# Second layer of a four-layer attention kernel: the query projection moves ahead of the four transposition units of TensorE's step

## The chip, the cores and the metric

The kernel runs on one core of one Trainium2 chip. The metric is the device time of one execution in microseconds (us). TensorE (PE in the profile) multiplies matrices, VectorE (DVE), ScalarE (ACT) and GpSimd (POOL) work on rows of 128 partitions, and SyncE (SP) issues the transfers.

## The reference, cut to what matters

Four layers run one after the other on `x` (16 sequences of 256 tokens, 128 features). Each normalises `x` and adds the outputs of an attention and of a feed-forward block. The change is in the second layer:

```
xn = layernorm(x)
q, k, v = split(xn @ w_qkv)                  # 16 heads of 64
scores  = where(mask, q @ k.T / 8, -inf)     # local + global + causal mask, 256 x 256 per head
out     = (softmax(scores) @ v) @ w_out
for e in 8 experts:                          # gates: the top 2 of sigmoid(xn @ gate_w.T) + bias
    acc += square(relu((xn * gate_e) @ w_up[e].T)) @ w_down[e].T
x = x + out + acc
```

## The kernel before, in words

The second layer (`second_layer`, from L1132) goes over the tokens in 8 passes of 512 tokens (two sequences), and in each pass over 8 pairs of heads. That makes N = 64 pieces of work. Each engine has a program of its own, a loop over s from -1 to 67, written out by hand, and the engines meet only through semaphores (`past(engine, count, n)` is a wait until a count has come to n). The work is a pipeline over s: in step s TensorE computes the scores of piece s-1, turns the softmax weights of piece s-2, and multiplies the turned weights of piece s-3 with the values. Wide products are made of three matmuls each, since the operands are held as a rounded part and its rest (names with `hi` and `lo`).

TensorE's order in one ordinary step (L1355 to L1389) is:

- `scores(s-1)`, L1270: 16 matmuls that use half of the array's rows (64x128 in the trace), into the four banks PS[0] to PS[3];
- `weighted(s-3)`, L1283: 16 matmuls that use half of its columns (128x64), into the bank HEADS_OUT;
- `turned(s-2, 0)` and `turned(s-2, 1)`, L1300: three transposes of 128x128 each, of a unit (one sequence and head) of softmax weights, into PS[u], L1305;
- `project("q", s)`, L1252: three matmuls of 512 columns, L1257 to L1259, into one bank of a ring of two;
- `turned(s-2, 2)` and `turned(s-2, 3)`;
- in one step of eight `logits`, L1240 (four tiny matmuls for the experts' gates);
- `project("k", s)`, the same three lines;
- `output(s-3)`, L1308: three matmuls, L1316 to L1318, of the heads of piece s-3 into the sum ACC;
- `up(2(s-2))`, L1320, in some steps `gates_turned`, `turn` or `turned_back`, then `down(s-3)`, L1330, `up(2(s-2)+1)` and `values(s+1)`, L1261.

`output` waits (L1314) for the count `s_or`, which VectorE raises when it has formed the rest of the heads in `heads_rest` (L1549, L1552):

```
def heads_rest(g):
    past(dve, s_ot, g + 1)
    past(dve, o_f, g - 1)
    dve.tensor_tensor(ot_lo[g % 2], HEADS_OUT[:, :], ot_hi[g % 2].bitcast(F32), ALU.subtract).then_inc(s_or.s, 1)
```

VectorE's order in a step (L1564 to L1601) is `maxima(s-1, 0..3)` (L1527, L1528), `turned_out(s-2, 0)` (the copy of a turned unit out of its bank, L1537, which waits for that unit's transposes), `sums(s-1, 0)` (a reciprocal, L1532), `turned_out(s-2, 1)`, `heads_rest(s-3)`, `turned_out(s-2, 2)` and `(s-2, 3)`, `sums(s-1, 1)`, in three steps of eight a part of `gates` (L1513 to L1515 and others), `gated(2(s-2))` (L1546, which waits for `up` and frees its ring bank), in some steps parts of the normalisation, and `gated(2(s-2)+1)`.

ScalarE's order (L1446 to L1473) is the exponentials of units 0 and 1 (L1395, L1396), `heads_out(s-3)` (L1401), the exponentials of unit 2, the copy of the projected queries (`projected`, L1415), those of unit 3, the copy of the projected keys, and the squares and values. GpSimd multiplies the softmax weights with the reciprocals (`weights`, L1613, behind `sums`) and squares the experts' rows (`squared`, L1619, L1622, behind `gated` and `down`). SyncE only loads gates and weights (L1649 and others). The banks of the ring are handed round in the order of a list `ITEMS` (L1171), in which the queries already stand ahead of the gates' logits and the keys.

The last layer (`last_layer`, from L2121) has the same attention pipeline with other line numbers: `weighted` L2240 and L2244, `turned` L2253, `heads_rest` L2407, its copy L2402, `output` L2265 to L2267. It isn't touched.

Of the kernel before, what the change touches and what calls it, by code (L numbers as in the profile page):

```python
# [76 lines left out]
def past(eng, count, n):  # L77

    if n > 0:
        eng.wait_ge(count.s, count.base + n)  # L80


def program(nc, ins, out):
# [3 lines left out]
    with ctx:  # L87
# [1041 lines left out]
        UNITS = 4  # L1129
        ended = {}  # L1130

        def second_layer():  # L1132

            L, N = W["l1"], N16
# [91 lines left out]
            def pe_(pe):  # L1226
# [6 lines left out]
                def turn(i):  # L1233
                    to = ring("t", i)
                    past(pe, ln_x, i + 1)
                    for t in range(4):
                        mm = pe.transpose(to[:, t * 128:(t + 1) * 128], xnc[:, t, :], ident)
                    mm.then_inc(r_full.s, 1)

                def logits(i):  # L1240
                    to = ring("g", i)
                    taken(pe, "t", i)
                    for t in range(4):
                        mm = pe.matmul(to[:, t * E1:(t + 1) * E1], xnT[:, t * 128:(t + 1) * 128], L["gw"], start=True, stop=True, skip_group_check=True)
                    mm.then_inc(r_full.s, 1)

                def gates_turned(i):
                    to = ring("w", i)
                    past(pe, g_w, i + 1)
                    pe.transpose(to[0:4 * E1, 0:128], wt.rearrange("p t e -> p (t e)"), ident).then_inc(r_full.s, 1)  # L1250

                def project(kind, g):  # L1252
                    to, n = ring(kind, g), "qk".index(kind)
                    i, j = divmod(g, PAIRS)
                    x, xr, ws = x_hi[i % 2], x_lo[i % 2], slice(j * 128, (j + 1) * 128)
                    past(pe, xs_s, i + 1)
                    pe.matmul(to, qk_hi1[:, n, ws], x, start=True, stop=False)  # L1257
                    pe.matmul(to, qk_hi1[:, n, ws], xr, start=False, stop=False)
                    pe.matmul(to, qk_lo1[:, n, ws], x, start=False, stop=True).then_inc(r_full.s, 1)  # L1259
# [10 lines left out]
                def scores(g):  # L1270
                    taken(pe, "k", g)
                    for p in range(2):
                        past(pe, s_te, UNITS * (g - 2) + 2 * p + 2)
                        at = p * 256
                        for n in range(2):
                            r = slice(64 * n, 64 * n + 64)
                            pe.matmul(PS[2 * p + n][:, Q0], qs[r, at:at + 128], ks[r, at:at + 128], start=True, stop=True, skip_group_check=True)  # L1277
                        for n in range(2):
                            r = slice(64 * n, 64 * n + 64)
                            pe.matmul(PS[2 * p + n][:, Q1], qs[r, at + 128:at + 256], ks[r, at:at + 256], start=True, stop=True,  # L1280
                                      skip_group_check=True).then_inc(s_f.s, 1)

                def weighted(g):  # L1283
                    i, j = divmod(g, PAIRS)
                    past(pe, s_te, UNITS * (g + 1))
                    taken(pe, "v", i * PAIRS + j // 4 * 4 + 3)
                    past(pe, s_or, g)
                    v, at = v_sb[j // 4], j % 4 * 128
                    for p in range(2):
                        for n in range(2):  # L1290
                            r, h = slice(64 * n, 64 * n + 64), slice(at + n * HD, at + (n + 1) * HD)
                            pe.matmul(HEADS_OUT[r, p * 256:(p + 1) * 256], v[:, 2 * p, h], pt[2 * p + n][:, 0:256], start=True, stop=False,  # L1292
                                      skip_group_check=True)
                        for n in range(2):
                            r, h = slice(64 * n, 64 * n + 64), slice(at + n * HD, at + (n + 1) * HD)
                            mm = pe.matmul(HEADS_OUT[r, p * 256 + 128:(p + 1) * 256], v[:, 2 * p + 1, h], pt[2 * p + n][:, 256:384], start=False, stop=True,
                                           skip_group_check=True)
                    mm.then_inc(s_pv.s, 1)

                def turned(g, u):  # L1300
                    past(pe, s_nm, UNITS * g + u + 1)
                    if g + 1 < N:
                        past(pe, s_mx, UNITS * (g + 1) + u + 1)
                    for c, to in ((2, 0), (0, 1), (1, 2)):
                        mm = pe.transpose(PS[u][:, to * 128:(to + 1) * 128], pr[g % 2][u][:, c * 128:(c + 1) * 128], ident)  # L1305
                    mm.then_inc(s_t.s, 1)

                def output(g):  # L1308
                    i, j = divmod(g, PAIRS)
                    if j == 0:  # L1310
                        past(pe, y_s, i)
                    if g == 0:
                        pe.wait_ge(outs_rest, 2)
                    past(pe, s_or, g + 1)  # L1314
                    hi, lo = wout_hi1[j // 4][:, j % 4 * 128:(j % 4 + 1) * 128], wout_lo1[:, j * 128:(j + 1) * 128]
                    pe.matmul(ACC[:, :], hi, ot_hi[g % 2], start=(j == 0), stop=False, skip_group_check=True)  # L1316
                    pe.matmul(ACC[:, :], hi, ot_lo[g % 2], start=False, stop=False, skip_group_check=True)
                    pe.matmul(ACC[:, :], lo, ot_hi[g % 2], start=False, stop=False, skip_group_check=True).then_inc(o_f.s, 1)  # L1318

                def up(u):  # L1320
                    g, c = divmod(u, 2)
                    i, e = divmod(g, PAIRS)
                    to, ws = ring("u", u), slice(e * HID1 + c * 128, e * HID1 + (c + 1) * 128)
                    if u == 0:
                        pe.wait_ge(weights_rest, 2)
                    pe.matmul(to, up_hi1[:, ws], x_hi[i % 2], start=True, stop=False)
                    pe.matmul(to, up_hi1[:, ws], x_lo[i % 2], start=False, stop=False)
                    pe.matmul(to, up_lo1[:, ws], x_hi[i % 2], start=False, stop=True).then_inc(r_full.s, 1)  # L1328
# [13 lines left out]
                def turned_back(i):  # L1342
                    to = ring("b", i)
                    past(pe, y_s, i + 1)
                    for t in range(4):
                        mm = pe.transpose(to[:, t * 128:(t + 1) * 128], yT[:, t * 128:(t + 1) * 128], ident)
                    mm.then_inc(r_full.s, 1)
# [7 lines left out]
                for s in range(-1, N + 4):  # L1355
                    if 0 <= s - 1 < N:
                        scores(s - 1)
                    if 0 <= s - 3 < N:
                        weighted(s - 3)
                    if 0 <= s - 2 < N:  # L1360
                        turned(s - 2, 0)
                        turned(s - 2, 1)
                    if 0 <= s < N:
                        project("q", s)
                    if 0 <= s - 2 < N:
                        turned(s - 2, 2)
                        turned(s - 2, 3)
                    if s >= 0 and (s + 1) % PAIRS == 0 and s + 1 < N:
                        logits((s + 1) // PAIRS)
                    if 0 <= s < N:  # L1370
                        project("k", s)
                    if 0 <= s - 3 and s < N:
                        output(s - 3)
                    if 0 <= s - 2 < N:
                        up(2 * (s - 2))
                    if s > 1 and s % PAIRS == 1 and s < N:
                        gates_turned(s // PAIRS)
                    if s >= 0 and (s + 2) % PAIRS == 0 and s + 2 < N:
                        turn((s + 2) // PAIRS)
                    if s >= 11 and (s - 11) % PAIRS == 0:  # L1380
                        turned_back((s - 11) // PAIRS)
                    if 0 <= s - 3 < N:
                        down(s - 3)
                    if 0 <= s - 2 < N:
                        up(2 * (s - 2) + 1)
                    if N <= s < N + 3:
                        output(s - 3)
                    if s + 1 < N:
                        values(s + 1)  # L1389
# [1225 lines left out]
```

## Time and profile before

| | |
|---|---|
| median of 3 runs | 2011.28 us (2008.94 to 2012.91) |
| profiled execution, its own time | 2011.47 us |
| its span, first to last instruction | 2009.6 us |
| mean granted TensorE clock | 0.955 of full speed |
| busy: PE, DVE, ACT, POOL | 91%, 70%, 60%, 52% |
| second layer's loop in the span | about 425 to 1104 us |

The span is what the trace holds; the own time of the same execution lies 1.9 us above it. The layer in question runs at about 10 us a step. Sums below are made against 2011.47 us, which lies 0.19 us above the median.

How to read the rows: a timeline row gives the start, the duration, the engine, the line and the operands, and in brackets how long the engine sat idle before it and which instruction released it. PEld is TensorE's weight load; it overlaps the matmuls of PE, whose ends are modelled. A row of the chain of waits gives the start, the time that the piece adds to the chain, and the line.

### The profile page before, as it was taken

The numbers are of one execution on the slowest core, as the hardware profiler recorded it, in microseconds if no ns is written. First come the engines' busy times: TensorE is split into PE (matmuls) and PEld (weight loads), VectorE is DVE, ScalarE is ACT, GpSimd is POOL, SyncE is SP. The second block draws the span as 40 slices with busy tenths as digits, with TensorE's granted clock in tenths as the row PEclk, the third lists the DMA queues.
The fourth block names the chain that finished last, engine by engine and source line by source line (L and its number), as shares of the span: only waits on it lengthen the run. The fifth ranks groups of instructions, "written<-read, shape, count | busy, mean of one in ns | idle before, by whom it ended". The sixth has DMA issues, their size and how long they took to land.

```text
span 2009.6 us, 40805 instructions
## 1 busy us (share of the span) xinstructions
PE 1836.1 (91%) x13210; PEld 1351.0 (67%) x13210; DVE 1406.1 (70%) x4876; ACT 1207.0 (60%) x3497; POOL 1039.9 (52%) x1489
## 2 busy tenths in 40 slices
PE   5788787559899999999999899999998999999998
PEld 3555565347677777777776566666665777777776
DVE  6999974447577777777765666666665777777775
ACT  3444243246566666666665555555556787777885
POOL 3111345838688888888887311111113555555554
PEclk9788689879999999999999999999998999999999
DMA  6100014530301101011011000000000000000000
GB/s 189 35 1 1 2 24 126 87 96 17 126 12 44 27 19 33 12 44 28 17 36 30 1 1 1 1 1 1 1 1 1 7 2 7 7 7 7 7 2 12
DMA packets 74976, 53.66 MB, mean 27 GB/s; under 512 B 7056, under 2 KB 72976, under 8 KB 73872
## 3 DMA queue, kind: packets, MB, share of 16 engines
q1 hardware_dynamic: 69136, 46.73, 8.3%
q0 software_dynamic: 5632, 4.33, 1.5%
q8 instruction: 109, 1.79, 0.4%
q14 instruction: 99, 0.81, 0.1%
HBM read 40.30 MB, written 10.75 MB: 25 GB/s over the span
## 4 chain that ended last, share of the span: by engine, by line
PE 60%; DVE 10%; ACT 5%; issue 3%; POOL 2%; DMA 1%; POOLq 0%; SPq 0%; DVEq 0%; ACTq 0%
PE bank L2253 4%; PE bank L1305 3%; PE bank L2240 3%; PE bank L2228 3%; PE bank L1280 3%; PE bank L1292 2%; PE bank L2225 2%; PE bank L1277 2%; PE bank L1745 2%; PE bank L1816 2%; PE bank L2205 1%; PE bank L2206 1%; PE bank L2207 1%; PE bank L1337 1%; PE bank L1338 1%
## 5 line engine op out<-in xcount | busy, mean ns | idle before, releaser
L2463 POOL TENSOR_TENSOR work<-work 128x128 f32<-128x128 f32 (+1 forms) x512 | 243.4, 507 | 224.3 <-DVE work L2397 224.2
L1613 POOL TENSOR_TENSOR work<-work 128x128 f32<-128x128 f32 (+1 forms) x512 | 247.3, 514 | 79.4 <-DVE work L1532 78.8
L1546 DVE SCALAR_TENSOR_TENSOR work<-bank,w_f 128x512 f32<-128x512 f32 x128 | 88.1, 689 | 113.0 <-PE bank L1328 73.7
L1406 ACT ACTIVATE l_squares_hi<-work 128x512 fp32r<-128x512 f32 x128 | 80.3, 628 | 112.1 <-PE bank L1339 87.8
L1537 DVE COPY work<-bank 128x384 f32<-128x384 f32 x256 | 133.9, 544 | 18.6 <-PE bank L1305 18.6
L2402 DVE COPY work<-bank 128x384 f32<-128x384 f32 x256 | 133.9, 544 | 17.5 <-PE bank L2253 17.3
L2308 ACT ACTIVATE work<-work 128x128 f32<-128x128 f32 x256 | 100.6, 393 | 60.6 <-DVE work L2393 60.6
L2309 ACT ACTIVATE work<-work 128x256 f32<-128x256 f32 x256 | 127.1, 496 | 0.0
L1396 ACT ACTIVATE work<-work 128x256 f32<-128x256 f32 x256 | 126.9, 496 | 0.0
L2392 DVE CUSTOM_DVE_ANT_0 work<-bank,mask 128x128 f32<-128x128 f32 x256 | 73.3, 286 | 74.2 <-PE bank L2228 74.1
L2100 POOL TENSOR_TENSOR work<-work,minus_half 128x4 f32<-128x4 f32 x8 | 8.5, 1060 | 225.5 <-DVEq L1962 225.5
L1395 ACT ACTIVATE work<-work 128x128 f32<-128x128 f32 x256 | 100.6, 393 | 33.0 <-DVE work L1528 33.0
L323 POOL TENSOR_TENSOR w_l<-qk,w_const 128x304 f32<-128x304 f32 x16 | 12.2, 765 | 187.9 <-ACT qk L427 187.9
L1305 PE MATMUL bank<-w_const,work 128*128 128x128 f32 x768 | 108.1, 277 | 0.2 <-POOL work L1613 0.2
L2253 PE MATMUL bank<-w_const,work 128*128 128x128 f32 x768 | 108.1, 277 | 0.0
L1528 DVE CUSTOM_DVE_ANT_0 work<-bank,mask 128x256 f32<-128x256 f32 x256 | 107.4, 419 | 0.0
L2393 DVE CUSTOM_DVE_ANT_0 work<-bank,mask 128x256 f32<-128x256 f32 x256 | 107.3, 419 | 0.0
L1527 DVE CUSTOM_DVE_ANT_0 work<-bank,mask 128x128 f32<-128x128 f32 x256 | 73.4, 287 | 45.6 <-PE bank L1280 45.6
L441 ACT ACTIVATE w_l<-bank 76x512 f32<-76x512 f32 x128 | 71.2, 590 | 51.8 <-PE bank L811 51.5
L2253 PEld LDWEIGHTS bank<-w_const,work 128*128 128x128 f32 x768 | 86.8, 141 | 20.1 <-issue 11.4
L1305 PEld LDWEIGHTS bank<-w_const,work 128*128 128x128 f32 x768 | 86.6, 140 | 20.2 <-issue 11.0
L1619 POOL TENSOR_TENSOR w_l<-work 128x512 f32<-128x512 f32 x64 | 66.9, 1046 | 44.4 <-PE bank L1339 37.5
(415 smaller groups left out, 5950.3 us busy)
## 6 DMA issues: line engine op xcount, KB each, us to landing
w_f<-gates SPq DMA_DIRECT2D x64, 256.0 KB, 5.2
w_l<-in_l SPq DMA_DIRECT2D x1, 3210.5 KB, 11.5
w_l<-in_l SPq DMA_DIRECT2D x2, 1540.0 KB, 7.8
w_f<-in_f SPq DMA_DIRECT2D x1, 3072.0 KB, 13.9
x_sb<-in_x SPq DMA_DIRECT2D x4, 512.0 KB, 5.8
normed_rows<-work SPq DMA_DIRECT2D x1, 2048.0 KB, 9.3
even_experts<-x_sb SPq DMA_DIRECT2D x8, 256.0 KB, 3.6
residual<-x_sb SPq DMA_DIRECT2D x1, 2048.0 KB, 9.7
```

The lines of the kernel that those rows point to most:

```text
L1305: mm = pe.transpose(PS[u][:, to * 128:(to + 1) * 128], pr[g % 2][u][:, c * 128:(c + 1) * 128], ident)
L1395: act.activation(w[:, Q0], w[:, Q0], ACT.Exp, scale=-1.0, bias=nmx[:, g % 2, u, 0:1], accum_out=sm[:, g % 2, u, 0:1])
L1396: act.activation(w[:, Q1], w[:, Q1], ACT.Exp, scale=-1.0, bias=nmx[:, g % 2, u, 1:2], accum_out=sm[:, g % 2, u, 1:2]).then_inc(s_ex.s, 1)
L1528: dve.tensor_tensor_reduce(w[:, Q1], PS[u][:, Q1], mask1[:, Q1], -1.0, BIG, ALU.add, ALU.min, nmx[:, g % 2, u, 1:2]).then_inc(s_mx.s, 1)
L1537: dve.tensor_copy(pt[u], PS[u][:, 0:384]).then_inc(s_te.s, 1)
L1613: ins_ = pool.tensor_tensor(w, w, spread(rc[:, g % 2, u, q:q + 1], w.shape[1]), ALU.mult)
L2253: mm = pe.transpose(PS[u][:, to * 128:(to + 1) * 128], pr[g % 2][u][:, c * 128:(c + 1) * 128], ident)
L2308: act.activation(w[:, Q0], w[:, Q0], ACT.Exp, scale=-1.0, bias=nmx[:, g % 2, u, 0:1], accum_out=sm[:, g % 2, u, 0:1])
L2309: act.activation(w[:, Q1], w[:, Q1], ACT.Exp, scale=-1.0, bias=nmx[:, g % 2, u, 1:2], accum_out=sm[:, g % 2, u, 1:2]).then_inc(s_ex.s, 1)
L2393: dve.tensor_tensor_reduce(w[:, Q1], PS[u][:, Q1], mask3[:, Q1], -1.0, BIG, ALU.add, ALU.min, nmx[:, g % 2, u, 1:2]).then_inc(s_mx.s, 1)
L2402: dve.tensor_copy(pt[u], PS[u][:, 0:384]).then_inc(s_te.s, 1)
L2463: ins_ = pool.tensor_tensor(w, w, spread(rc[:, g % 2, u, q:q + 1], w.shape[1]), ALU.mult)
```

## The change

TensorE's program alone is changed, and in it the order of two calls. In each step the query projection is issued right behind `weighted`, and the four units of turns follow it together, ahead of the logits and the key projection. No instruction is added or removed, the waits inside the functions are the same, and no other engine's program, no buffer and no bank is changed.

```
@@ -1357,14 +1357,11 @@
                         scores(s - 1)
                     if 0 <= s - 3 < N:
                         weighted(s - 3)
-                    if 0 <= s - 2 < N:
-                        turned(s - 2, 0)
-                        turned(s - 2, 1)
                     if 0 <= s < N:
                         project("q", s)
                     if 0 <= s - 2 < N:
-                        turned(s - 2, 2)
-                        turned(s - 2, 3)
+                        for u in range(UNITS):
+                            turned(s - 2, u)
                     if s >= 0 and (s + 1) % PAIRS == 0 and s + 1 < N:
                         logits((s + 1) // PAIRS)
                     if 0 <= s < N:
```

## Rows read from the trace of the kernel before

**Rows 1.** Busy time by stretch: us, PE, PEld, DVE, ACT, POOL, granted clock, DMA

```profile
620.00:680.00 60.00, 59.89 (x406) 46.98 (x404) 45.35 (x159) 40.54 (x131) 50.28 (x72) 1.00 0.07 17
...
1340.00:1400.00 60.00, 57.09 (x321) 39.96 (x322) 37.58 (x123) 32.34 (x76) 12.10 (x8) 1.00 0.00 1
...
525.00:545.00 20.00, 14.32 (x77) 10.45 (x77) 8.33 (x28) 7.67 (x23) 9.54 (x14) 0.83 0.37 114
```

**Rows 2.** Chain of waits, one ordinary step of the second layer

```profile
784.47 0.58 PE bank L1292 x4
...
785.27 0.43 PE bank L1292 x4
...
785.92 0.81 PE bank L1305 x6
...
787.43 0.66 PE bank L1305 x6
...
789.25 0.23 PE bank L1318
```

**Rows 3.** Timeline of VectorE in that step

```profile
786.44 0.56 DVE L1537 COPY work<-bank 128x384 f32<-128x384 f32 x1 [0.28 <-PE bank L1305]
...
787.44 0.68 DVE L1552 TENSOR_TENSOR l_heads_lo<-bank,l_heads_hi 128x512 fp32r<-128x512 f32 x1
...
790.22 0.69 DVE L1546 SCALAR_TENSOR_TENSOR work<-bank,w_f 128x512 f32<-128x512 f32 x1 [0.90 <-PE bank L1328]
```

**Rows 4.** Timeline of TensorE's weight loads in that step

```profile
782.89 0.30 PEld L1277 LDWEIGHTS bank<-work 64*128 64x128 f32 x4 [0.36 <-issue]
...
785.85 0.64 PEld L1305 LDWEIGHTS bank<-w_const,work 128*128 128x128 f32 x6 [0.17 <-issue]
...
788.40 0.19 PEld L1316 LDWEIGHTS bank<-l_heads_hi,l_wout_hi 128*128 128x128 f32 x1
```

**Rows 5.** Waits of the copies' line, whole layer; then a step with logits

```profile
  PE bank L1305: 18.6, 56
...
487.42 0.55 DVE L1537 COPY work<-bank 128x384 f32<-128x384 f32 x1
...
490.19 0.19 PEld L1316 LDWEIGHTS bank<-l_heads_hi,l_wout_hi 128*128 128x128 f32 x1
```

**Rows 6.** Second layer's last step: a three-matmul product straight behind `weighted`

```profile
1097.83 0.19 PEld L1337 LDWEIGHTS bank<-l_squares_hi,l_down_hi 128*128 128x128 f32 x1 [0.17 <-POOL l_squares_lo L1622]
...
1098.40 0.40 PE L1339 MATMUL bank<-l_squares_hi,l_down_lo 128*128 128x512 f32 x1
```

**Rows 7.** Last layer's end, timeline: twelve transposes together, then `output`

```profile
1997.56 1.53 PE L2253 MATMUL bank<-w_const,work 128*128 128x128 f32 x12
...
1999.08 0.68 DVE L2407 TENSOR_TENSOR l_heads_lo<-bank,l_heads_hi 128x512 fp32r<-128x512 f32 x1
...
1999.82 0.19 PEld L2265 LDWEIGHTS bank<-l_heads_hi,l_wout_hi 128*128 128x128 f32 x1 [0.97 <-DVE l_heads_lo L2407]
```

**Rows 8.** Last layer's end, chain of waits through the same place

```profile
1999.82 0.50 PE bank L2265
...
2000.55 0.23 PE bank L2267
```

**Rows 9.** Timelines of GpSimd and ScalarE in the ordinary step

```profile
787.16 1.90 POOL L1613 TENSOR_TENSOR work<-work 128x128 f32<-128x128 f32 x4 [0.68 <-DVE work L1532]
...
792.17 1.04 POOL L1619 TENSOR_TENSOR w_l<-work 128x512 f32<-128x512 f32 x1 [0.88 <-PE bank L1339]
...
786.30 0.58 ACT L1401 ACTIVATE l_heads_hi<-bank 128x512 fp32r<-128x512 f32 x1
...
787.65 0.58 ACT L1415 ACTIVATE work<-bank 128x512 f32<-128x512 f32 x1
```

**Rows 10.** Timeline of a step with the second part of `gates`

```profile
502.75 0.69 DVE L1546 SCALAR_TENSOR_TENSOR work<-bank,w_f 128x512 f32<-128x512 f32 x1
...
503.67 0.19 PEld L1266 LDWEIGHTS bank<-l_wv_hi,l_xn_hi 128*128 128x128 f32 x1
```

More of the change, by code:

```diff
@@ L1359, in pe_ @@
                         weighted(s - 3)
-                    if 0 <= s - 2 < N:
-                        turned(s - 2, 0)
-                        turned(s - 2, 1)
                     if 0 <= s < N:
@@ L1365, in pe_ @@
                     if 0 <= s - 2 < N:
-                        turned(s - 2, 2)
-                        turned(s - 2, 3)
+                        for u in range(UNITS):
+                            turned(s - 2, u)
                     if s >= 0 and (s + 1) % PAIRS == 0 and s + 1 < N:
```

## The prediction, made before the changed kernel was run

> **What bounds the kernel now.** I read the busy time by stretch first, to see which engine limits the layer that is changed. In 60 us of the second layer TensorE is busy 59.89 us at the full granted clock, VectorE 45.35, ScalarE 40.54, GpSimd 50.28 [rows 1]. So the layer runs at TensorE's pace, about 10 us a step, and the reader should take two things from it: nothing is won unless TensorE does less or its lost moments shrink, and anything that makes TensorE wait is paid in full.
>
> Then the chain of waits through one ordinary step. It is TensorE alone, one instruction behind the other. Six transposes cost 0.81 us behind `weighted` but 0.66 us behind the query projection [rows 2]; the first four matmuls of `weighted` cost 0.58 us and the like four later 0.43 us. These 0.15 us are what it costs when a block of one array shape follows a block of another; the weight loads show it as an idle 0.17 us ahead of the transposes [rows 4].
>
> Then VectorE's timeline, because `output` waits for it. Its first copy of a turned unit starts at 786.44 after an idle 0.28 us that ends with TensorE's transposes [rows 3]. Two copies, a reciprocal and `heads_rest` follow without a pause: `heads_rest` starts 1.00 us behind that copy and ends at 787.44 + 0.68 = 788.12. TensorE loads the weights of `output` at 788.40 [rows 4]. **The slack is 0.28 us**, and that is the number on which this prediction rests. The line of the copies says how general it is: 56 waits for the transposes, 18.6 us together [rows 5]. Reading each step's copy, 54 of the 61 steps that have both a query projection and an `output` wait there (53 times 0.28 us, once longer), with `output` 0.27 to 0.29 us behind `heads_rest`; two of the 56 waits lie in the last steps, which have no projection. In the seven steps with logits the copy (at 487.42) doesn't wait, and `output` loads at 490.19 [rows 5], 2.77 us behind the copy's start instead of 788.40 - 786.44 = 1.96.
>
> **The change part by part.**
>
> *What is removed, added.* No instruction, no DMA. TensorE issues the same instructions; SyncE's, GpSimd's, ScalarE's and VectorE's queues keep their order.
>
> *The query projection moved up.* It gets nothing from it: ScalarE copies the queries out at 787.65, back to back behind its exponentials [rows 9], not when TensorE is ready. Nor is it held up in its new place: its bank was freed by the second `gated` of the step before, which stands ahead of the maxima on VectorE. So this part is costed at nothing; if that `gated` were late, TensorE would wait for it here.
>
> *The shape change in front of it.* The product of three matmuls that stands straight behind `weighted` in the layer's last step has its first weight load after an idle 0.17 us and ends at 1098.40 + 0.40 = 1098.80, 0.97 us behind that load [rows 6]. So the query projection, whose load would start at 785.85 as the transposes' did, ends at 786.82; the shape change is paid in front of it, not saved.
>
> *The turns moved down.* The rows of six transposes give 0.11 us each [rows 2], and twelve together took 1.53 us [rows 7], so the burst itself is neither faster nor slower. The first unit then ends at 786.82 + 0.33 = 787.15. Before, it ended at 785.92 + 0.81 - 0.33 = 786.40, and the copy began 0.04 us later. So the first copy now starts at 787.19: **0.75 us later**. VectorE waits 1.03 us in place of 0.28.
>
> *What is queued behind that wait.* Everything on VectorE up to `gated`: it ends 0.75 us later too. `heads_rest` ends at 788.12 + 0.75 = 788.87 (ScalarE's half, from 786.30, is long done [rows 9]). `output`'s load follows such a release after 0.06 us: 1999.08 + 0.68 = 1999.76, load at 1999.82 [rows 7]. That puts it at 788.93 where it stood at 788.40.
>
> *What TensorE loses.* Not all of 0.53 us. When the load is what TensorE waits for, the three matmuls end 2000.55 + 0.23 - 1999.82 = 0.96 us behind it [rows 8]; in the full stream they end at 789.48 [rows 2], 1.08 behind it [rows 4]. So `output` ends at 789.89 in place of 789.48: **0.41 us a step**. The loss doesn't feed itself, since the whole step then shifts: VectorE's 0.90 us of slack ahead of `gated` [rows 3] takes the 0.75.
>
> *GpSimd.* Its weights wait for the reciprocals and start 0.75 us later; it then idled 0.88 us ahead of the squares, which wait for `down` [rows 9], and `down` moves by 0.41. Covered; without that idle time `down` of a later step could be held up by 0.75 - 0.41 = 0.34 us.
>
> *Steps with the second part of `gates`.* There `gated` ends at 502.75 + 0.69 = 503.44 and the values' load follows at 503.67 [rows 10]. Later by 0.75 us and 0.06 for the release, it lands at 504.25, against 503.67 + 0.41: 0.17 late, of which 0.12 is again hidden. Seven such steps: 7 x 0.05 = 0.35 us.
>
> *Steps with logits.* No wait (2.77 us). The twelve transposes and the keys end at 786.82 + 1.32 + 0.70 = 788.84 in place of 789.25 + 0.23 - 0.69 = 788.79: 7 x 0.05 = 0.35 us.
>
> *Sum.* 54 x 0.41 + 0.35 + 0.35 = 22.8 us on the profiled execution's own 2011.47 us, which is 0.19 above the median: **2034.3 us**, 1.1% slower.
>
> *Bounds of the one unknown.* What no row shows is the query projection behind `weighted` together with its waits. Low: the shape change is hidden by the long matmuls; the delay is then 0.70 - 0.15 = 0.55 us, the loss 0.21 a step, and the time 2011.47 + 11.3 + 0.7 = 2023.5. High: the load idles as long as the one ahead of the scores, 0.36 us instead of 0.17 [rows 4]; the loss is 0.60, the time 2011.47 + 32.4 + 0.7 = 2044.6. A gain is excluded by the data: the first copy cannot start before the transposes that now stand behind three matmuls of 0.23 us. I take 0.41, since rows 6 show the very succession of instructions.
>
> The Trainium skill (TensorEngine Tiling, section Key Properties) says that a change of the tiling mode, not just of the tile, drains TensorE. By it the drain falls due behind `weighted` whichever block comes next, which gives the 2034.3 us; were the 0.15 us only slow issue that long matmuls can hide, it would be the 2023.5 us. The trace agrees with the rule: 0.81 against 0.66, 0.58 against 0.43 [rows 2].
>
> **The rivals.**
>
> *Faster.* The lost 0.15 us behind `weighted` goes, and `output` isn't held up: 61 x 0.15 = 9.2 us, 2002.3 us. The place is `heads_rest`, and it decides at a delay of 0.34 us of the first copy (0.75 - 0.41); below that TensorE loses nothing. For it: rows 6 stand next to a release by GpSimd, so their 0.17 is not a pure shape change. Against it: three matmuls alone are 0.70 us, and the copies did wait for the transposes in 54 of 61 steps. Chance 0.03.
>
> *No change.* VectorE catches up inside its chain, or the first copy's release was not the transposes. For it: VectorE is busy only three quarters of the time. Against it: its idle time lies ahead of that copy and behind the copies, not between. 2011 us, chance 0.04.
>
> *The clock.* TensorE's new pauses let its clock fall. A stretch of 20 us with one long wait shows a mean of 0.83; with levels of 1 and 0.5 that is 6.8 us at half speed and 3.4 us lost [rows 1]. Once in each of the 8 passes, it adds 27 us: 2061 us. Against it: the third layer keeps 1.00 with TensorE busy 57.09 of 60 us, and the changed step would idle 0.41 of 10.4 us, 4% against its 5%. Chance 0.04.
>
> **How the numbers follow.** The forecast, with its bounds, has 0.89. A measurement of this kernel can tell about 0.2%, 4 us, from no change, and even the low bound is 12 us slower. The range runs from the low bound to the high one with a little for the runs' spread of 2 us: 2022 to 2045. Faster 0.03, same 0.04, slower 0.93 (forecast and clock).
>
> **What would show it.** In the changed profile: the wait of the copies' line for the transposes grows from 0.28 to about 1.03 us in 54 steps, some 58 us in all; a new wait of the first `output` load for `heads_rest`, about 0.4 to 0.6 us, 54 times; none in the steps with logits; the ordinary step 10.4 us; TensorE's clock unchanged. The prediction is wrong if `output` shows no wait, or if the first copy starts less than 0.34 us later than before, counted from the end of `weighted`.

## The result and the profile after

The changed kernel takes 2031.58 us (median of 4 runs, 2029.26 to 2035.01), the kernel before 2010.11 us in the same comparison (4 runs, 2006.4 to 2012.91). The ratio is 1.0104 with a 95% interval of 1.008 to 1.0128: about 1% slower. The profiled execution took 2032.72 us (span 2030.9 us), 21.25 us more than the profiled execution before. The line numbers of the changed kernel are three lower than before from the end of TensorE's loop on: the copies are L1534, `heads_rest` is L1549, `gated` L1543.

The same stretch of the second layer, columns as in [rows 1]:

```profile
620.00:680.00 60.00, 59.48 (x409) 45.10 (x408) 43.91 (x163) 40.79 (x131) 48.00 (x66) 1.00 0.08 19
```

TensorE still looks full, and the clock is untouched. The busy column hides most of the loss. In the full stream a matmul is drawn 0.39 us long though the next one starts 0.23 us behind it, so the drawn end of the last matmul covers a part of a pause, and the first one that waited is drawn longer (0.50 us). The place to look is the chain of waits, here through the same step (s = 35) as in [rows 2 to 4]:

```profile
795.94 0.43 PE bank L1257
796.37 0.23 PE bank L1258
796.60 0.23 PE bank L1259
796.83 0.34 PE bank L1305 x3
...
798.20 0.69 DVE l_heads_lo L1549
798.89 0.14 issue
799.03 0.47 PE bank L1316
...
799.73 0.23 PE bank L1318
```

This step was called ordinary, but it is the first of a pass, which also holds `turned_back` (L1346): it took 10.46 us before and takes 10.92 now, where the steps without such an extra took 10.00 and take 10.37 to 10.42. The order of its instructions up to `output` is that of the others.

In [rows 2] the chain was TensorE from end to end. Now it leaves TensorE after three transposes, runs through VectorE, and comes back at `output` (L1316). The query projection pays the change of array shape: 0.43 us for its first matmul against 0.23 for the others. The transposes no longer do: three in 0.34 us.

VectorE in that step, to be set beside [rows 3]:

```profile
797.20 0.56 DVE L1534 COPY work<-bank 128x384 f32<-128x384 f32 x1 [1.02 <-PE bank L1305]
...
798.20 0.68 DVE L1549 TENSOR_TENSOR l_heads_lo<-bank,l_heads_hi 128x512 fp32r<-128x512 f32 x1
...
800.70 0.69 DVE L1543 SCALAR_TENSOR_TENSOR work<-bank,w_f 128x512 f32<-128x512 f32 x1 [0.81 <-PE bank L1328]
```

and TensorE's weight loads, beside [rows 4]:

```profile
795.87 0.19 PEld L1257 LDWEIGHTS bank<-l_xn_hi,l_qk_hi 128*128 128x128 f32 x1 [0.17 <-issue]
...
799.00 0.19 PEld L1316 LDWEIGHTS bank<-l_heads_hi,l_wout_hi 128*128 128x128 f32 x1 [0.59 <-issue]
...
809.86 0.19 PEld L1316 LDWEIGHTS bank<-l_heads_hi,l_wout_hi 128*128 128x128 f32 x1 [0.50 <-DVE l_heads_lo L1549]
```

The first copy waits 1.02 us where it waited 0.28; counted from the first load behind `weighted` it starts 1.33 us on (797.20 - 795.87) in place of 0.59 (786.44 - 785.85 in [rows 3, 4]), 0.74 us later. `heads_rest` ends at 798.88, and `output`'s load, which used to come 0.28 us behind it, follows 0.12 us behind it after an idle of its own. In the steps that are not the first of a pass it follows 0.05 us behind; the last line of the fence is the load of such a step (s = 36). Over the layer, the waits of the copies' line and of `output`'s line are:

```profile
  PE bank L1305: 54.8, 63
...
L1316 PEld LDWEIGHTS bank<-l_heads_hi,l_wout_hi x64: 186/187/189, 446.9 to 1121.9; 128*128 128x128 f32 x64
...
  DVE l_heads_lo L1549: 25.5, 54
  issue: 4.7, 8
```

The copies' waits rose from 18.6 us [rows 5] to 54.8 (the first copy now waits in the seven steps with logits too, 0.3 us each), and `output` got a wait that it didn't have: 46 times on the load's row for `heads_rest`, and 8 times where the row says "issue" (the first step of each pass, which also waits for the sum of the pass before; in the fence the 54 counts load and matmul rows together, 46 and 8). That is 54 steps, the number forecast. The second line of the fence gives a measure that leaves out everything outside the loop: from the first to the last load of `output` the changed kernel needs 1121.9 - 446.9 = 675.0 us. The kernel before needs 652.0:

```profile
L1316 PEld LDWEIGHTS bank<-l_heads_hi,l_wout_hi x64: 187/189/189, 448.6 to 1100.6; 128*128 128x128 f32 x64
```

So the loop is 23.0 us longer, and the work ahead of it happened to be 1.7 us shorter in this execution (446.9 against 448.6). Below, "the loop" means this stretch in the one profiled execution of a kernel, and each experiment's is given beside its time, the median of its runs. The two can differ by some us: one wait of about 6 us in the loop, and the lower clock behind it, came out up to 1 us longer or shorter from trace to trace.

### The profile page after: what moved, and what is told of

Same layout as the page of the kernel before. It is cut to its first block, busy times and chain, and to the rows that moved or that the text cites. A ratio compares the mean times of both kernels' runs of the same rounds, so it can differ in the third digit from the quotient of the medians.

```text
span 2030.9 us, 40805 instructions
## 1 busy us (share of the span) xinstructions
PE 1849.1 (91%) x13210; PEld 1347.5 (66%) x13210; DVE 1410.0 (69%) x4876; ACT 1205.9 (59%) x3497; POOL 1040.1 (51%) x1489
## 4 chain that ended last, share of the span: by engine, by line
PE 57%; DVE 13%; issue 6%; ACT 4%; POOL 2%; DMA 0%; POOLq 0%; DVEq 0%; ACTq 0%
PE bank L2250 4%; PE bank L2237 3%; PE bank L1292 3%; PE bank L2225 3%; PE bank L1280 3%; PE bank L2222 2%; DVE l_heads_lo L1549 2%; PE bank L1277 2%; PE bank L1742 2%; PE bank L1813 2%; PE bank L1337 1%; PE bank L2202 1%; PE bank L2203 1%; PE bank L1338 1%; PE bank L2204 1%
## 5 line engine op out<-in xcount | busy, mean ns | idle before, releaser
L1534 DVE COPY work<-bank 128x384 f32<-128x384 f32 x256 | 134.0, 545 | 54.8 <-PE bank L1305 54.8
L1543 DVE SCALAR_TENSOR_TENSOR work<-bank,w_f 128x512 f32<-128x512 f32 x128 | 88.1, 689 | 104.2 <-PE bank L1328 64.4
L2250 PE MATMUL bank<-w_const,work 128*128 128x128 f32 x768 | 108.1, 277 | 0.0
L1305 PE MATMUL bank<-w_const,work 128*128 128x128 f32 x768 | 94.3, 273 | 0.0
```

Source lines behind the costliest of these rows:

```text
L1534: dve.tensor_copy(pt[u], PS[u][:, 0:384]).then_inc(s_te.s, 1)
```

## The experiments

**Theory W**: all of the loss is `output` waiting for `heads_rest`, which VectorE can't reach before the first copies, which wait for transposes that now stand behind three matmuls. **Rival P**: the loss lies in TensorE's own new order, the burst of twelve transposes or the shape change ahead of the projection.

### The wait removed on VectorE

The changed order of TensorE stays; on VectorE, `heads_rest` moves into the idle time ahead of the copies:

```
+                    if 0 <= s - 3 < N:
+                        heads_rest(s - 3)
                     if 0 <= s - 2 < N:
                         turned_out(s - 2, 0)
...
                         turned_out(s - 2, 1)
-                    if 0 <= s - 3 < N:
-                        heads_rest(s - 3)
```

> The changed order of TensorE is kept; on VectorE heads_rest is moved ahead of the first copy, into the 1.02 us in which VectorE waits for the transposes. Theory W (the whole loss is output waiting for heads_rest): heads_rest can start when ScalarE's half is done, about 0.7 us behind the start of the query projection, ends about 0.9 us ahead of output, output doesn't wait, and the time returns to the kernel before plus at most 61 x 0.05 us for the dearer weight load: 2010 to 2014 us. Rival P (the loss lies in TensorE's own new order: the burst of twelve transposes or the change of array shape ahead of the projection): nothing changes, about 2031 us.

Measured: 2010.84 us against 2007.25 for the kernel before in that comparison, ratio 1.0021 (1.0009 to 1.0034). The loop is 656.1 us, 4.1 more than before and 18.9 less than changed. VectorE's timeline:

```profile
793.11 0.69 DVE L1549 TENSOR_TENSOR l_heads_lo<-bank,l_heads_hi 128x512 fp32r<-128x512 f32 x1 [0.75 <-ACT l_heads_hi L1398]
793.71 0.55 DVE L1534 COPY work<-bank 128x384 f32<-128x384 f32 x1
```

The load of `output` follows at 794.64, 0.84 us behind `heads_rest`, with no idle time, and no wait of its line is left in the whole layer. The ordinary step takes 10.03 to 10.04 us by the starts of the scores, against 10.00 before and 10.39 changed. P falls: projection and burst stand as in the changed kernel. What remains of the loop's 4.1 us is 0.03 us a step for the dearer shape change behind `weighted`, 0.3 us more at `gates_turned` in one step of eight, and 0.9 us once in the layer's last steps (both below).

### The control for it

TensorE's order of before, with `heads_rest` moved in the same way:

```
+                    if 0 <= s - 3 < N:
+                        heads_rest(s - 3)
                     if 0 <= s - 2 < N:
                         turned_out(s - 2, 0)
...
-                    if 0 <= s - 3 < N:
-                        heads_rest(s - 3)
```

> TensorE's order of before; only VectorE's order is changed, heads_rest ahead of the first copy as in the first experiment. It is the control for that one. Theory W: output did not wait before and doesn't now; TensorE is the bound, so the ordinary step stays at 10.00 us and the time that of before within 3 us. VectorE's first copy then starts about 0.4 us later, as heads_rest takes the idle 0.28 us and more. If moving heads_rest were itself a gain of several us, the return of the first experiment would prove nothing about output's wait.

Measured: 2010.96 us against 2007.57, ratio 1.0014 (1.000 to 1.0028); the loop is 654.8 us, 2.8 more than before. The ordinary step stays at 10.00 us. So moving `heads_rest` is no gain in itself, and the first experiment's return is the removed wait. Of the 2.8 us, 2.1 lie in the step with `gates_turned` (11.04 us against 10.73, seven times), where VectorE's gates come later. The other 0.9 lie in one of the last steps (s = 65), where `heads_rest` now holds up the copies behind it and a load of `down` waits for GpSimd's squares once more than before. Two thirds of what the first experiment still lost are these side effects of its cure; the order of TensorE by itself costs the 1.3 us between the two loops.

### The wait removed on TensorE

> The changed order is kept, but TensorE issues output behind the first up of the step, 0.70 us later, so that heads_rest (0.05 us ahead of output's load in the changed kernel, with 0.4 us of waiting) is done in time. Theory W: no wait for heads_rest, the time returns to that of before plus 0 to 4 us: 2010 to 2014 us. Rival P: about 2031 us, since projection and transposes stand as in the changed kernel.

```
-                    if 0 <= s - 3 and s < N:
-                        output(s - 3)
                     if 0 <= s - 2 < N:
                         up(2 * (s - 2))
+                    if 0 <= s - 3 and s < N:
+                        output(s - 3)
```

Measured: 2017.62 us against 2007.25, ratio 1.0055 (1.0038 to 1.0072): 3.6 us above the expected range, and 10.4 us above the kernel before where 0 to 4 was expected. The loop is 660.2 us. The ordinary step is 10.02 to 10.04 us, as expected, and `output` doesn't wait. But `up`, now 0.70 us earlier, meets waits of its own in other steps. TensorE's weight loads in the list of waits:

```profile
PEld bank L1250 <- issue: 9.8, 7, 1.4
PEld bank L1266 <- DVE work L1543: 9.4, 8, 6.7
PEld bank L1326 <- ACT work L1428: 3.0, 7, 0.4
```

The lines are `gates_turned` (7.3 us in the changed kernel), `values`, which waits for `gated` (one wait of 6.1 there, now eight), and `up`, which waits for ScalarE's copy of the logits (none there). So the wait for `heads_rest` is again shown to be the loss of the ordinary step; the cure moved 8 us of waits into the irregular steps.

### The wait made in the old order

> TensorE's order of before; on VectorE heads_rest stands one copy later (behind that of unit 2), so it ends about 0.50 us later, 0.28 of which is slack. Theory W: output's load comes at 0.50 + 0.06 - 0.28 = 0.28 us later, of which 0.12 is hidden: 54 x 0.16 = 8.6 us slower than before, about 2019 us (2015 to 2022). Rival P: TensorE's order is that of before, so the time is that of before, about 2010 us.

```
                         turned_out(s - 2, 1)
+                    if 0 <= s - 2 < N:
+                        turned_out(s - 2, 2)
                     if 0 <= s - 3 < N:
                         heads_rest(s - 3)
                     if 0 <= s - 2 < N:
-                        for u in (2, 3):
-                            turned_out(s - 2, u)
+                        turned_out(s - 2, 3)
```

Measured: 2034.18 us against 2007.25, ratio 1.0132 (1.0113 to 1.0152); the loop is 674.8 us. With TensorE's order of before, one line moved on VectorE costs as much as the change. So a wait at this place is enough for such a loss without TensorE's new order; but it is three times what I expected. The timeline says why, here in the first step of a pass:

```profile
796.67 0.56 DVE L1537 COPY work<-bank 128x384 f32<-128x384 f32 x1 [0.28 <-PE bank L1305]
...
798.02 0.56 DVE L1537 COPY work<-bank 128x384 f32<-128x384 f32 x1 [0.27 <-PE bank L1305]
798.50 0.68 DVE L1552 TENSOR_TENSOR l_heads_lo<-bank,l_heads_hi 128x512 fp32r<-128x512 f32 x1
```

The copy of unit 2 waits for its own transposes, which in the old order stand behind the projection. I had counted the copy (0.50 us) and not its wait (0.27). `heads_rest` starts 1.83 us behind the first copy, not 1.00: 0.83 later, so by the prediction's rule (delay, less the slack of 0.28, plus 0.06, less the hidden 0.12) TensorE loses 0.49 us; the ordinary step measured 10.48 to 10.51.

### Half of the delay

> TensorE: unit 0 is turned ahead of the query projection, units 1 to 3 behind it. Theory W: the first copy starts as before, the second waits for unit 1 and starts about 0.47 us later, so heads_rest ends about 0.47 us later, output's load 0.25 us, of which 0.12 is hidden: 54 x 0.13 = 7 us slower than before, about 2017 us (2013 to 2021). Rival P: the burst is nine in place of twelve and the shape change stands ahead of a transpose as before; if the shape change is to blame the time is that of before, if the burst is, about half of the loss stays, 2020 us.

```
+                    if 0 <= s - 2 < N:
+                        turned(s - 2, 0)
                     if 0 <= s < N:
                         project("q", s)
                     if 0 <= s - 2 < N:
-                        for u in range(UNITS):
+                        for u in (1, 2, 3):
```

Measured: 2022.59 us against 2007.25, ratio 1.0069 (1.0053 to 1.0086); the loop is 664.4 us, 12.4 more than before. VectorE:

```profile
798.14 0.56 DVE L1536 COPY work<-bank 128x384 f32<-128x384 f32 x1 [0.28 <-PE bank L1305]
...
799.17 0.56 DVE L1536 COPY work<-bank 128x384 f32<-128x384 f32 x1 [0.39 <-PE bank L1305]
799.65 0.68 DVE L1551 TENSOR_TENSOR l_heads_lo<-bank,l_heads_hi 128x512 fp32r<-128x512 f32 x1
```

The first copy waits 0.28 us as before, the second now 0.39. `heads_rest` starts 1.51 us behind the first copy, 0.51 later than before, and the rule gives 0.51 - 0.28 + 0.06 - 0.12 = 0.17 us a step; the ordinary step measured 10.17 to 10.19. The time lies above the expected range because the delay was put 0.04 us too low and the irregular steps were left out. Those with `gates_turned` take 11.11 us against 10.73. Those with `turn`, the transposes of the next pass's tokens (L1237), take 10.98 against 10.46: `turn` waits 0.56 us there for ScalarE's copy of the keys, a wait that the kernel before doesn't have.

### The wait doubled

> The changed order of TensorE; on VectorE heads_rest stands behind all four copies, so it ends two copies, about 1.0 us, later than in the changed kernel. This time no copy on the way waits for a later transposition, since all twelve transposes are over by then. Theory W: TensorE already waits there, so the whole delay is paid: 54 x 0.95 to 1.0 us, and in the 7 steps with logits, whose slack was 0.70 us, about 0.2 us each: 53 to 56 us above the changed kernel, 2081 to 2088 us. Rival P (the loss lies in TensorE's order): 2031 us.

```
-                    if 0 <= s - 3 < N:
-                        heads_rest(s - 3)
                     if 0 <= s - 2 < N:
                         for u in (2, 3):
                             turned_out(s - 2, u)
+                    if 0 <= s - 3 < N:
+                        heads_rest(s - 3)
```

Measured: 2080.03 us, ratio 1.0356 (1.0329 to 1.0383), 1 us below the expected range and 48.5 us above the changed kernel's median; the loop is 717.6 us, 42.6 more than the changed kernel's. The order of TensorE is the changed one, so P is wrong again. VectorE, and TensorE's load behind it:

```profile
807.94 0.56 DVE L1534 COPY work<-bank 128x384 f32<-128x384 f32 x1 [1.02 <-PE bank L1305]
...
809.87 0.68 DVE L1549 TENSOR_TENSOR l_heads_lo<-bank,l_heads_hi 128x512 fp32r<-128x512 f32 x1
```

```profile
810.60 0.19 PEld L1316 LDWEIGHTS bank<-l_heads_hi,l_wout_hi 128*128 128x128 f32 x1 [1.45 <-DVE l_heads_lo L1549]
```

`heads_rest` starts 0.93 us later behind the first copy than in the changed kernel (1.93 against 1.00), and the ordinary step grew from 10.39 to 11.32, by the same 0.93: once TensorE waits, the delay is paid one for one. The loop grew less than the 53 us expected, mainly in one place. In the steps with `gates_turned` it grew by 0.15 us only (11.45 against 11.30), since `output`'s longer wait swallows the wait for the gates, which is gone in the seven: 7 x (0.93 - 0.15) = 5.5 us.

### The price of the one long wait

> TensorE's order of before; SyncE issues the two loads of the third and fourth layer's weights behind the second pass's eight loads of gates, not ahead of them. It measures the price of the one long wait in the stretch in which the clock fell, on which a rival of the prediction rested. If the price is the wait of 6.3 us and the 3 us or so at the lower clock: about 9 us faster than before, about 1999 us. If only the wait goes and the clock costs nothing, 6 us faster. If the gates are late for another reason than these loads, no change.

The base is the kernel before; in SyncE's loop over the passes:

```
-                    if i == 1:
-                        sp.dma_start(regions["l2"][:, :], ins["l2"]).then_inc(w_in["l2"], 16)
-                        sp.dma_start(regions["l3"][:, 0:width("l3")], ins["l3"]).then_inc(w_in["l3"], 16)
                     for e in range(E1):
...
+                    if i == 1:
+                        sp.dma_start(regions["l2"][:, :], ins["l2"]).then_inc(w_in["l2"], 16)
+                        sp.dma_start(regions["l3"][:, 0:width("l3")], ins["l3"]).then_inc(w_in["l3"], 16)
```

Measured: 2000.84 us against 2007.57, ratio 0.9962 (0.9945 to 0.9978); the loop is 643.0 us, 9.0 less than before. The medians differ by 6.7 us, and the interval reaches from 4.4 to 11.0, so the times alone don't tell the expected 9 us from the 6; the two traces do. The stretch of [rows 1] that had the low clock:

```profile
525.00:545.00 20.00, 20.00 (x139) 15.57 (x138) 13.11 (x51) 14.11 (x45) 16.32 (x24) 1.00 0.17 27
```

The wait of 6.3 us was the gates' transfers queued behind two large loads of later layers, and with it the fall of the clock is gone: 9.0 us of the loop in all, 2.7 more than the wait itself. All of it lies in two steps: s = 10, which holds the wait, went from 16.82 to 10.00 us, and s = 11 behind it from 12.68 to 10.46. The prediction's clock rival put such a fall at 3.4 us, from the mean clock; the size was about right. The new pauses never caused one: read in stretches of 20 us, the layer's loop shows a clock below 1.00 in the changed kernel only in its first 20 us (0.91, before 0.93) and in the stretch of the long wait (0.83, as before), and so it is with the pauses of 1.45 us in the experiment ahead of this one.

### A version faster than both

> As the run before it (loads behind the gates), and gates_turned on TensorE behind down instead of ahead of it. Seven steps of the kernel before wait 0.46 us there for VectorE's gates, 3.2 us together, and in the changed kernel 0.6 us each, a term that the prediction left out. Theory W (a wait for VectorE that later work of TensorE can cover): 3 us less than the run before it, about 1996 us; if the gates' transfers then come too late, as much or more is lost again.

On top of the run before it:

```
-                    if s > 1 and s % PAIRS == 1 and s < N:
-                        gates_turned(s // PAIRS)
...
                     if 0 <= s - 3 < N:
                         down(s - 3)
+                    if s > 1 and s % PAIRS == 1 and s < N:
+                        gates_turned(s // PAIRS)
```

Measured: 1996.63 us against 2007.57, ratio 0.9937 (0.9917 to 0.9956); the loop is 638.7 us, 4.3 less than in the run before it. The waits of the line of `gates_turned` over the layer: eight in the kernel before (first fence), and in the run ahead of this one, too; one here, that of the layer's start.

```profile
  issue: 9.8, 8
  DVE work L1521: 6.9, 8
```

```profile
  issue: 3.8, 1
  DVE work L1521: 3.7, 1
```

The step that holds it went from 10.73 to 10.12 us. This kernel has TensorE's old order for the query projection, and is 0.6% faster than the kernel before and, by the two ratios, about 1.7% faster than the changed one.

## Why the prediction was right

*The bound and the slack.* TensorE was the bound, and the slack of 0.28 us between `heads_rest` and `output` was the number that decided. Removing the wait in two ways (`heads_rest` moved up, `output` moved back) and making it in the old order (`heads_rest` moved down) show it as the cause of what the ordinary step lost. That the rows of the step s = 35 stood for the others did no harm: the slack is 0.27 to 0.29 us in all 54 steps.

*The delay of the first copy.* Forecast 0.75 us, measured 0.74. The shape change stays ahead of whatever block follows `weighted`: an idle 0.17 us ahead of the projection's first load, as ahead of the transposes before. The first matmul behind it adds 0.43 us to the chain, the next 0.23. So the forecast's middle held and its low bound, with the shape change hidden, did not occur. The rule of the Trainium skill that stood beside it (TensorEngine Tiling, Key Properties: a change of tiling mode drains the engine) agrees with this trace; no run here tells a drain from another cost of the same size. In the seven steps with `turn` the copy waits 0.18 us and not 1.02, since VectorE comes late to it (see below); that is mainly why the copies' waits are 54.8 us and not the 58 forecast.

*The loss per step.* Forecast 0.41 us; most ordinary steps grew from 10.00 to between 10.37 and 10.40 us, about 0.39. The part of the wait that is hidden (0.12 us) was read from the last layer's end, and without it the forecast would have been 54 x 0.53 = 29 us.

*The sum.* Forecast 22.8 us; the loop grew by 23.0 and the profiled execution by 21.25. That the loop's figure is so near is luck in part: errors on both sides cancel. The ordinary loss was put 0.02 us too high (54 x 0.02 = 1.1 us), and the 14 steps with the second part of `gates` or with logits, forecast at 0.7 us together, added 0.03 us each at most. On the other side three kinds of steps grew by more than 0.39 us, seven of each, 2.5 us together: those with `gates_turned` by 0.56 (10.73 to 11.29), those with `turn` by 0.50 (10.46 to 10.96), and the first steps of a pass by 0.47 (10.46 to 10.93).

The steps with `gates_turned` were left out: TensorE waits there for VectorE's gates, which come later with everything else on VectorE, and these waits rose from 0.46 to 0.62 us, 7 x 0.16 = 1.1 us. In the list of waits of the changed kernel, with the new wait of `turn` below it:

```profile
PE bank L1250 <- DVE work L1518: 4.4, 7, 0.6
...
PEld bank L1237 <- ACT work L1412: 2.4, 7, 0.4
```

The prediction asked who waits for `gated` and who waits for the reciprocals, but not who waits for the gates that stand between them in VectorE's order. In the first step of a pass the load of `output` waits for two counts and comes 0.12 us behind `heads_rest`, not the 0.06 taken for the release.

*GpSimd.* Covered, as forecast: the wait of its weights for VectorE grew from 0.68 to 1.40 us in the step of [rows 9], and no new wait of TensorE for GpSimd appeared in the loop.

*VectorE and ScalarE around `turn`.* The forecast let VectorE's 0.90 us of slack ahead of `gated` take up the delay. That held but for the steps with a part of the normalisation between the two `gated`. Its four instructions took 2.05 us in all seven before and 3.34 to 3.38 in the changed kernel; here before and after, in the step s = 37:

```profile
811.29 2.05 DVE L1496 TENSOR_SCALAR work<-x_sb,work 128x128 f32<-128x128 f32 x4
```

```profile
822.55 3.35 DVE L1493 TENSOR_SCALAR work<-x_sb,work 128x128 f32<-128x128 f32 x4
```

In the experiment with the wait doubled the four took 1.11 us. Those drawn out in the changed kernel end 0.08 to 0.09 us behind an instruction of GpSimd, so the shifted times seem to bring the two engines into each other's way; no run tests that by itself. VectorE then starts the next maxima without a pause, ScalarE its exponentials late, and `turn` waits 0.35 us for ScalarE's copy of the keys.

*The rivals.* None came about. `heads_rest` didn't catch up, the shape change wasn't saved, and the clock stayed at 1.00 in the stretch shown, as it had in the third layer's stretch of [rows 1].

## What to carry to other kernels

When the bound engine's order is changed, find for each wait of that engine how long ago it was met, and follow the moved work's consumers through the other engines' queues until they come back to it: here 0.70 us of matmuls moved ahead of transposes came back as a wait of `output` three instructions of VectorE later. The price is the delay less the slack, and less what an early load used to hide; in a queue written out by hand, every consumer behind the delayed one has to be asked, the rare ones too (here `gates_turned` and `turn`). Such a wait can be cured on the other engine, by moving the instruction that is needed first into the idle time that the change has opened.

## What the runs showed that was not expected

A load that waits costs less than its delay: when `output`'s load is released late, its three matmuls end 0.96 us behind it, in the full stream 1.08, so 0.12 us of each wait is free. It showed in every experiment that made a wait, but not in the step from one wait to a longer one, which cost the full 0.93 us. The other surprise is the size of one queueing mistake outside the change: two large loads issued ahead of eight small ones cost 9.0 us of the loop (6.7 by the medians), a third or more of what this change lost.
